# Two graph-attention layers on one core: unread matmuls removed ahead of the second layer's score transposes

**Profiler page.** One profiled execution on the slowest core, in us unless ns is written; L12 is line 12 of the kernel. 1 busy time (PEld: TensorE's weight loads), 2 busy tenths in 40 slices (PEclk: granted clock), 3 DMA queues, 4 the chain that ended last, 5 costly groups with the idle time before them and its releaser, 6 DMA issues.

```text
span 440.5 us, 7199 instructions
## 1 busy us (share of the span) xinstructions
PE 281.7 (64%) x2334; PEld 225.1 (51%) x2334; DVE 315.5 (72%) x993; ACT 167.3 (38%) x467; POOL 179.6 (41%) x155
## 2 busy tenths in 40 slices
PE   0204428242668598597587695796964788899990
PEld 0103326131557487485476584574732346777770
DVE  3357589987799899896999885775566256877652
ACT  0025572100331542624524515417651047675650
POOL 0300004188705506408228125077776777750000
PEclk9999999999857556658585558566885999998995
DMA  5999999997767966884882001051133111220010
GB/s 125 326 415 427 425 351 426 260 404 272 272 218 304 387 224 245 337 313 151 331 311 91 8 4 25 0 72 28 26 52 50 25 28 25 39 34 12 13 36 15
DMA packets 24440, 78.24 MB, mean 178 GB/s; under 512 B 15827, under 2 KB 17875, under 8 KB 20309
## 3 DMA queue, kind: packets, MB, share of 16 engines
q1 hardware_dynamic: 11460, 70.83, 42.8%
q0 software_dynamic: 4608, 4.88, 7.0%
q10 hardware_dynamic: 8336, 2.13, 2.5%
HBM read 74.61 MB, written 3.21 MB: 177 GB/s over the span
## 4 chain that ended last, share of the span: by engine, by line
PE 33%; DVE 23%; ACT 12%; issue 10%; DMA 8%; POOL 5%; SPq 4%; another core or an unknown queue 2%; ACTq 1%; DVEq 0%; POOLq 0%
PE sums L437 10%; PE kbank L501 5%; PE work L420 4%; DVE edges L941 4%; DMA A<-in_adj_dram 4%; ACT scores L613 3%; PE work L429 3%; SPq L353 3%; PE kbank L444 3%; POOL Vga L369 3%; ACT PT L627 2%; DVE slots L951 2%; DVE scores L829 2%; POOL Vrows L369 2%
## 5 line engine op out<-in xcount | busy, mean ns | idle before, releaser
L941 DVE TENSOR_SCALAR edges<-A 128x4096 bf16<-128x4096 int32 x32 | 73.2, 2294 | 16.9 <-DMA A<-in_adj_dram 13.3
L369 POOL DMA_INDIRECT Vrows<-value_table,idx_all x72 | 71.9, 999 | 22.9 <-issue 21.3
L369 POOL DMA_INDIRECT Vga<-value_table,idx_all x36 | 46.6, 1295 | 71.8 <-PE sums L437 32.6
L469 PE MATMUL low<-code_w,edges 128*128 128x10 bf16 x1024 | 31.5, 169 | 42.2 <-DVE edges L941 42.2
L369 POOL DMA_INDIRECT Vgb<-value_table,idx_all x27 | 38.1, 1412 | 40.5 <-PE sums L437 17.3
L469 PEld LDWEIGHTS low<-code_w,edges 128*128 128x128 bf16 x1024 | 32.2, 104 | 43.4 <-DVE edges L941 43.2
L444 PE MATMUL kbank<-edges,before 128*128 128x512 bf16 x176 | 48.4, 417 | 0.5 <-ACT s L676 0.5
L613 ACT ACTIVATE scores<-work,s 128x384 f32<-128x384 f32 x64 | 31.9, 584 | 36.2 <-PE work L420 36.1
L620 ACT ACTIVATE weights<-scores,nguard 128x384 f32<-128x384 f32 x64 | 34.1, 606 | 24.6 <-DVE nguard L797 24.6
L420 PE MATMUL work<-cst,wT 128*128 128x128 f32 x192 | 32.2, 334 | 14.7 <-DVE wT L818 12.2
L829 DVE CUSTOM_DVE_ANT_0 scores<-work,scores 128x384 f32<-128x384 f32 x64 | 31.8, 553 | 13.2 <-ACT scores L613 12.9
(11 more groups left out here) (173 smaller groups left out, 543.4 us busy)
## 6 DMA issues: line engine op xcount, KB each, us to landing
A<-in_adj_dram SPq DMA_DIRECT2D x32, 2048.0 KB, 11.1
Vrows<-value_table,idx_all POOLq DMA_INDIRECT x72, 2.5
value_table<-V ACTq DMA_DIRECT2D x1, 1056.0 KB, 62.5
out_dram<-out_tiles ACTq DMA_DIRECT2D x8, 128.0 KB, 2.0
Vga<-value_table,idx_all POOLq DMA_INDIRECT x36, 5.9
value_table<-V SPq DMA_DIRECT2D x1, 528.0 KB, 7.5
value_table<-V SPq DMA_DIRECT2D x2, 264.0 KB, 4.8
cst<-const_tables_dram SPq DMA_DIRECT2D x1, 483.0 KB
```

Of the source, the lines that this page charges most:

```text
L369: nc.gpsimd.indirect_dma_start(out=rows[:, c, :], out_offset=None, in_=tab[L][0:reach, :], in_offset=bass.IndirectOffsetOnAxis(ap=idx_all[ ...
L469: last = nc.tensor.matmul(low[:, k % 2, b * CODES:(b + 1) * CODES], edges[:, k % 2, b * P:(b + 1) * P], code_w[:, :], start=True, stop=True)
L941: nc.vector.tensor_scalar(edges[:, k % 2, :], A[:, k, :], 0.0, None, ALU.is_gt).then_inc(edges_ready, 1)
```

**Old kernel.**

| what | value |
|---|---|
| median of 3 runs | 439.15 us |
| the profiled execution's own time | 442.3 us |
| its span | 440.5 us |
| TensorE (PE) matmuls | 281.7 us busy, 64%, 2334 instructions |
| VectorE (DVE) | 315.5 us busy, 72% |
| ScalarE (ACT) | 167.3 us busy, 38% |
| GpSimd (POOL) | 179.6 us busy, 41% |
| mean granted TensorE clock over the span | 0.796 |
| unread matmuls of the helper (L444) | 176, 48.4 us busy |

**Reference program.**

```python
h = maximum(layernorm(x), 0)
x = x + layer0(h, entity_embs, adj)
h = maximum(layernorm(x), 0)
Wh = h @ W                                   # the second layer
e = leaky_relu((Wh @ a1)[:, None] + (Wh @ a2)[None, :], 0.2)
attention = softmax(where(adj > 0, e, -9e15), axis=1)
x = x + elu(attention @ Wh)
```

**Change tried.** One call of the helper is taken out of the second layer's step. It ran in the steps that have a following group, v = 0 to 6, which makes 28 of the 176 unread matmuls. The calls before the values and before the transposes of the weights stay, and so do the larger ones ahead of the loop.

```diff
                     pe_values(pe, 1, v - 1, rows1(v - 1))
                 if has(v, -1):
 
-                    keep_busy_wide(4)
                     pe.wait_ge(leaky_done[1], v + 1)
                     pe_scores(pe, 1, v + 1)
                 if has(v, 0):
```

**Effect.** New time over old: 0.9879, so faster.

The kernel after took 434.22 us (432.62 to 436.16, 6 runs) against 439.19 us (438.66 to 440.96, 6 runs) for the kernel before: 4.97 us less, a ratio of 0.9879 with a 95% interval of 0.9841 to 0.9916. Its profiled execution took 436.16 us, over a span of 434.3 us.

A forecast was written before the change was run, and what follows sets the result against it. The prediction took the second layer's loop through TensorE and ScalarE as the bound: 439.15 - 5.2 = 434.0 us. One further clock fall of about 1.5 us made 435.5 us, range 432.8 to 441.5 us.

The forecast's parts named there:

- a ring of dependences: Second layer: values, four unread matmuls, next score transposes on TensorE, then ScalarE's Relu and probability copy, which starts the next values.
- 6 x 0.86 = 5.2: Second layer's later steps: six removed sets of four unread matmuls, 0.86 us each, save 5.2 us.
- The allowance for the clock: Second layer: less dense work allows one more fall from 2.4 to 1.2 GHz than before, costing about 1.5 us.
- the sum of 434.0 us: Whole kernel: 439.15 us less the 5.2 us of six sets, before anything is added for the clock.
- The feared case: Second layer: clock falls in nearly every iteration, six falls of 2 us each, 444.5 us; slower by over 0.2% had 0.26.
- The first set: Before the second group's transposes: removing it gains nothing, as TensorE still waits 1.83 us for VectorE after the unread matmuls.
- The slack of the exponentials: ScalarE before the Relu: exponentials done 1.90 us early; about 1.0 us remains after the change, so no new wait.

**Why the prediction was right.**

The change made the kernel 4.97 us faster, 434.22 us for 439.19; the forecast was 435.5 us, in a range of 432.8 to 441.5.

The main cause is the one that was named: the four unread matmuls stood in a ring of dependences, between the values of one group and the score transposes of the next, and delayed every later step by their own length. With the sets of the six later steps taken out and that of the first step kept, the kernel took 436.04 us against 442.0 for the kernel before on the same chip, a ratio of 0.9859 (0.9808 to 0.9910), no less a gain than the 0.9879 of the full change. In the profiles of that kernel and of one with only the first set taken out, the six steps from the first start of the values on take 47.48 and 52.62 us, both at full clock: 5.14 us, 0.857 for each set, for a forecast of 6 x 0.86 = 5.2. With eight matmuls instead of four the six steps took 57.84 us and the kernel was 1.2% slower. With the sets moved behind the transposes, beside ScalarE's work, TensorE did the same work and the kernel was still 1.2% faster. So it was the place of the work in the ring that cost the time. The price of one set fits what the Trainium skill, "TensorE: Matmul & The Clock Gate", section "Part 1: The HAM clock gate", gives for back-to-back matmuls of 512 columns at full clock, 215.7 ns from start to start: the trace agrees, with 0.86 us for four.

The allowance for the clock: one further fall to 1.2 GHz, at 1.5 us, was added to the sum of 434.0 us, which made 435.5. The measured median is 0.2 us from the sum and 1.3 from the forecast, so the medians show no such loss. That they come so close to the bare sum is in part luck, since the profiles show falls on both sides. With the full change, six steps took 50.29 and 48.99 us in two executions, 2.81 and 1.51 above the 47.48 without a fall; with the kernel before they took 54.29 and 52.63, so 1.66 and nothing. The two kernels with only some sets taken out had none. That makes a fall in two of three executions without the sets in these steps and in one of three with them, too few to say that the change makes falls likelier. The feared case, a fall in nearly every step, did not come: no profile shows more than one in the six steps.

The first set was called worth nothing, because TensorE waited 1.83 us for VectorE behind it. A second profile of the kernel before shows that wait too (1.54 us). There is a second reserve behind it that the prediction did not name: ScalarE's Relu on these scores stands behind the exponentials of the first group. In the kernel before the transposes ended at 361.91 us and the Relu, straight behind the exponentials, started at 362.86. With the first set alone taken out the kernel was 0.1 to 2.4 us faster (ratio 0.9972, 0.9945 to 0.9998), so "nothing" misses by little, and its profile explains only a small part. There the layer's first transposes ran at 1.2 GHz, the unread matmuls ran late, and TensorE came to the next transposes 0.35 us after VectorE; but these ended at 362.88 us and the Relu started at 363.60, behind the exponentials, so that four more matmuls of together 0.86 us would have cost about 0.2 us (an estimate). What made the rest of the difference was not found.

The slack of the exponentials was put at about 1.0 us after the change. It was 0.63 us in one step and none in the next, because their place in the step moved: they ended 3.38 us after the start of the values before, and 3.78 and 4.26 us after the change, when VectorE came later with what they wait for. In the second of these steps the chain of waits no longer ran over TensorE's transposes but over VectorE's scores and the exponentials. No step grew longer by it (7.74 to 8.01 us each at full clock). The next microsecond taken from TensorE here would find them in the way; that is argued from the slack, and no run shows it.

The two profiled spans differ by 6.2 us, more than the ring gave. Of that, 1.92 us came ahead of the changed steps, from gathers that began 1.30 us earlier and rows that landed earlier in that execution; in a second pair of profiles the same moment came 0.53 us later with the change than without. It is not counted as part of the gain.

**What to carry to other kernels.**

Before filler work is put on an engine to hold its clock, look at what waits for that engine behind it: in a ring of dependences each microsecond of filler is paid in every step, while the same filler beside another engine's work is nearly free (0.19 us instead of 0.86 here). To price such a piece, take the difference of two starts in the timeline, and count the steps in which nothing else ends the wait; look for that wait on the next engine too, as here a Relu that stood behind ScalarE's own exponentials hid what TensorE did late. Where two single profiles differ by more than the mechanism explains, find the place in the timeline where they part first: it may lie ahead of the change.

**What the runs showed of the hardware.**

The same idle time did not always bring the same clock. Before the first values of the layer TensorE was idle for 1.40 or 1.41 us in four executions; in three of them the values took 2.89 us, at 2.4 GHz, and in the kernel after they took 3.93 us: there the clock fell while they ran, and the mean granted clock of that step was 0.68. TensorE was busy for 10.56 of the 10.62 us of this step, since at the lower clock its work takes longer (2.77 us for the score transposes, 1.48 in a step at 2.4 GHz); the next two steps, with 0.76 us idle in each, stayed at 2.4 GHz.

The unread matmuls before the transposes were not needed to hold the clock in every execution: with the six sets taken out, the six steps ran at 1.00 throughout in one execution.

At the start of the layer the clock differed from one execution to the next. The first transposes took 1.53 us in the five executions in which TensorE had been idle for 2.27 to 2.91 us before them, and 1.85 to 2.82 us in the three with 3.38 to 3.49 us. The transposes behind the unread matmuls ran at 1.2 GHz twice (2.79 us), each time after 2.45 or 2.46 us of idle time, and took 1.50 or 1.53 us after 1.54 to 1.83 us of it.
